# Splitting q one step sooner in a windowed-attention block, with doubled GpSimd buffers

## The diff under test

The split of q moves from step 3 to step 2, and within the step to its end. GpSimd's padded q and its sum get two buffers; the copy of q into the padded buffer comes ahead of the step's exponentials on ScalarE, and VectorE's copy stays behind them. TensorE's v product waits for the latter copy. Weight pieces go 3, 2, nine times 1, and 3 to a turn (before, 2 a turn), through three staging buffers in place of four.

```diff
-Q_SPLIT_AT = 3
+Q_SPLIT_AT = 2
+PIECES_AT = [3, 2] + [1] * (TURNS - 3) + [3]
...
-        qpad = sb("qpad", [P, PADW, PADW])
-        conv = [sb(f"conv{b}", [P, N]) for b in range(2)]
-        conv_pool, tap = sb("conv_pool", [P, N]), sb("tap", [P, N])
+        qpad = sb("qpad", [P, 2, PADW, PADW])
+        conv_room = sb("conv_room", [P, 3 * N])
+        conv = [conv_room[:, N * b:N * (b + 1)] for b in range(2)]
+        conv_pool, tap = [sb(f"conv_pool{b}", [P, N]) for b in range(2)], conv_room[:, 2 * N:3 * N]
...
-        stage = [t[:, 0:PIECE] for t in (*z, r, sq)]
+        stage = [t[:, 0:PIECE] for t in (z[1], r, sq2)]
...
                 if n == 0:
-                    pe.wait_ge(a_q, t.t + 1)
+                    pe.wait_ge(a_qp, t.t + 1)
...
+            def copy_q_pool(t):
+                act.wait_ge(p_q, t.t + 1)
+                if t.t >= 2:
+
+                    act.wait_ge(g_conv, ALL_TURNS[t.t - 1].pool0())
+                act.activation(qpad[:, t.t % 2, 2:2 + WR, 2:2 + WR], win(front[:, 0:N]), ACT.Identity, bias=col("bq", t.head)).then_inc(a_q, 1)
+
             def copy_q(t):
-                act.wait_ge(p_q, t.t + 1)
                 if t.t >= 1:
 
                     act.wait_ge(v_qs, 2 * t.t)
-                src = win(front[:, 0:N])
-                act.activation(padded(2 * QROW + 2), src, ACT.Identity, bias=col("bq", t.head)).then_inc(a_qp, 1)
-                if t.t >= 1:
-
-                    act.wait_ge(g_conv, t.pool0())
-                act.activation(qpad[:, 2:2 + WR, 2:2 + WR], src, ACT.Identity, bias=col("bq", t.head)).then_inc(a_q, 1)
+                act.activation(padded(2 * QROW + 2), win(front[:, 0:N]), ACT.Identity, bias=col("bq", t.head)).then_inc(a_qp, 1)
...
+                if t and k == Q_AT:
+                    copy_q_pool(t)
                 if 0 <= s < UNITS:
                     exps(s)
                 if t and k == Q_AT:
...
-                if t and k == Q_SPLIT_AT:
-                    q_split(t)
                 if ended(s - TURN_LAG):
                     invert_sums((s - TURN_LAG) // 2)
                     scale_attended((s - TURN_LAG) // 2)
...
                     next_feat(b, p)
+                if t and k == Q_SPLIT_AT:
+                    q_split(t)
...
-                    pool.wait_ge(v_conv, t.conv0())
+                elif t.t >= 2:
+
+                    pool.wait_ge(v_conv, ALL_TURNS[t.t - 1].conv0())
...
-                for n in range(PER_TURN * t.t, min(PER_TURN * (t.t + 1), len(pieces))):
+                for n in range(sum(PIECES_AT[:t.t]), sum(PIECES_AT[:t.t + 1])):
                     split_piece(n)
```

More of the change, by code:

```diff
@@ L290, in build @@
         both = lambda name, shape, dt=F32: [sb(f"{name}{w}", shape, dt) for w in (1, 2)]
-        tsum = sb("tsum1", [P, TM]), relu[0][:, :, :].rearrange("p a n -> p (a n)")
+        tsum = conv_room, relu[0][:, :, :].rearrange("p a n -> p (a n)")
         tsum_hi, tsum_lo = both("tsum_hi", [P, TM], F32R), both("tsum_lo", [P, TM], F32R)
@@ L316, in build @@
         s_gate, v_gate = sem("sync_waited"), sem("vector_waited")
-        s_stage = [sem(f"weights_staged{b}") for b in range(4)]
+        s_stage = [sem(f"weights_staged{b}") for b in range(3)]
         g_split_hi, g_split = sem("weights_hi_done"), sem("weights_split")
@@ L349, in win, with tap_of @@
             return ap.rearrange("p (a b) -> p a b", a=WR)
-        def tap_of(k):
-            return qpad[:, k // 5:k // 5 + WR, k % 5:k % 5 + WR]
+        def tap_of(t, k):
+            return qpad[:, t.t % 2, k // 5:k // 5 + WR, k % 5:k % 5 + WR]
         def padded(a):
@@ L376, in build @@
                 pieces.append((src[:, c:c + PIECE], fl[0][:, c:c + PIECE], fl[1][:, c:c + PIECE]))
-        PER_TURN = -(-len(pieces) // (TURNS - 3))
+        assert sum(PIECES_AT) == len(pieces)
         @block.sync
@@ L466, in _ @@
             load_x(2, 0)
-            for n in range(PER_TURN):
+            for n in range(PIECES_AT[0]):
                 load_piece(n)
@@ L485, in _ @@
                     load_x(t.g, t.head + 1)
-                for n in range(PER_TURN * (t.t + 1), min(PER_TURN * (t.t + 2), len(pieces))):
+                for n in range(sum(PIECES_AT[:t.t + 1]), sum(PIECES_AT[:t.t + 2])):
                     load_piece(n)
@@ L763, in tap_product @@
                 k = TAPS - ACT_TAPS + n
-                act.activation(win(tap_act[n % 2][:, :]), tap_of(k), ACT.Copy, scale=col("dw", t.head * TAPS + k)).then_inc(a_tap, 1)
+                act.activation(win(tap_act[n % 2][:, :]), tap_of(t, k), ACT.Copy, scale=col("dw", t.head * TAPS + k)).then_inc(a_tap, 1)
             def copy_k(t, n):
@@ L877, in _ @@
             dve.memset(ones[:, :], 1.0).then_inc(s_set, 1)
-            dve.memset(qpad[:, :, :], 0.0).then_inc(s_set, 1)
+            dve.memset(qpad[:, :, :, :], 0.0).then_inc(s_set, 1)
             dve.memset(qps[:, :], 0.0).then_inc(s_set, 1)
@@ L922, in q_split @@
                 dve.wait_ge(g_conv, t.pool_end())
-                dve.tensor_tensor(q_total, q_total, conv_pool[:, :], ALU.add).then_inc(v_conv, 1)
+                dve.tensor_tensor(q_total, q_total, conv_pool[t.t % 2][:, :], ALU.add).then_inc(v_conv, 1)
                 dve.wait_ge(v_conv, t.conv0() + t.conv_steps)
@@ L1084, in _ @@
                     next_feat(b, p)
+                if t and k == Q_SPLIT_AT:
+                    q_split(t)
                 for part in LN0_VEC.get(s, ()):
                     if part == "add0":
-                        dve.wait_ge(g_split, len(pieces))
                         add_proj(0, 0)
@@ L1128, in conv_taps @@
                     pool.wait_ge(s_setv, 1)
-                else:
-                    pool.wait_ge(v_conv, t.conv0())
+                elif t.t >= 2:
+                    pool.wait_ge(v_conv, ALL_TURNS[t.t - 1].conv0())
                 for kind, n in t.pool_order:
@@ L1134, in conv_taps @@
                         k = t.dve_taps + n
-                        out, w = tap if n else conv_pool, col("dw", t.head * TAPS + k)
-                        pool.tensor_tensor(win(out[:, :]), tap_of(k), w.unsqueeze(2).broadcast_to([P, WR, WR]), ALU.mult).then_inc(g_conv, 1)
+                        out, w = tap if n else conv_pool[t.t % 2], col("dw", t.head * TAPS + k)
+                        pool.tensor_tensor(win(out[:, :]), tap_of(t, k), w.unsqueeze(2).broadcast_to([P, WR, WR]), ALU.mult).then_inc(g_conv, 1)
                         if n:
                             pool.wait_ge(g_conv, done + t.added_by("own", n) - 1)
-                            pool.tensor_tensor(conv_pool[:, :], conv_pool[:, :], tap[:, :], ALU.add).then_inc(g_conv, 1)
+                            pool.tensor_tensor(conv_pool[t.t % 2][:, :], conv_pool[t.t % 2][:, :], tap[:, :], ALU.add).then_inc(g_conv, 1)
                     else:
@@ L1143, in conv_taps @@
                         pool.wait_ge(g_conv, done + t.added_by("act", n) - 1)
-                        pool.tensor_tensor(conv_pool[:, :], conv_pool[:, :], tap_act[n % 2][:, :], ALU.add).then_inc(g_conv, 1)
+                        pool.tensor_tensor(conv_pool[t.t % 2][:, :], conv_pool[t.t % 2][:, :], tap_act[n % 2][:, :], ALU.add).then_inc(g_conv, 1)
             def split_piece(n):
```

## The program it belongs to

```python
# per window of 14x14 (N = 196 positions), 4 heads in cascade
for i in range(4):
    feat = chunk[i] if i == 0 else feat + chunk[i]
    q, k, v = split(Wqkv[i] @ feat + bqkv[i])          # 16, 16, 64 rows
    q = depthwise_conv_5x5(q, Wdw[i]) + bdw[i]         # 25 taps, zero padding
    attn = softmax(q.T @ k * 16 ** -0.5 + bias[i])     # 196 x 196
    feat = v @ attn.T
x = layernorm(x + Wproj @ relu(concat(feats)) + bproj)
out = layernorm(x + Wfc2 @ gelu(Wfc1 @ x + b1) + b2)
```

## Where the time went without the edit

| | |
|---|---|
| time, median of 3 runs | 533.71 us (531.47 to 534.29) |
| the profiled execution: time, span of its slowest core | 531.86 us, 530.0 us |
| TensorE busy (matmul) | 478.9 us, 90% |
| VectorE busy | 322.0 us, 61% |
| ScalarE busy | 298.2 us, 56% |
| GpSimd busy | 291.0 us, 55% |
| granted TensorE clock, slowest core | 0.969 |

### One profiled run, no edit

One profiled execution on the slowest core, in us unless ns is written; L12 is line 12 of the kernel. 1 busy time (PEld: TensorE's weight loads), 2 busy tenths in 40 slices (PEclk: granted clock), 3 DMA queues, 4 the chain that ended last, 5 costly groups with the idle time before them and its releaser, 6 DMA issues.

```text
span 530.0 us, 8978 instructions; the slowest of 8 cores (524.6 to 530.0 us)
## 1 busy us (share of the span) xinstructions
PE 478.9 (90%) x2868; PEld 415.9 (78%) x2868; DVE 322.0 (61%) x865; ACT 298.2 (56%) x625; POOL 291.0 (55%) x360
## 2 busy tenths in 40 slices
PE   4588888888789879999999999999999999999981
PEld 3488777777678779998888888888888888888981
DVE  8889999998799782364344536444743564252443
ACT  4479889898789664543544354435434443544540
POOL 5888888886555214554455454546453644454541
PEclk9689999999899999999999999999999999999995
DMA  8645454554223513011002101110200020001010
GB/s 206 155 110 117 108 151 119 106 118 99 49 70 78 137 41 78 1 40 41 0 2 69 40 0 40 39 40 1 74 5 24 1 61 1 0 1 39 2 41 22
DMA packets 33676, 30.85 MB, mean 58 GB/s; under 512 B 5499, under 2 KB 27899, under 8 KB 33629
## 3 DMA queue, kind: packets, MB, share of 16 engines
q1 hardware_dynamic: 33629, 30.27, 22.8%
HBM read 16.15 MB, written 6.89 MB: 43 GB/s over the span
## 4 chain that ended last, share of the span: by engine, by line
PE 70%; DVE 15%; DMA 4%; ACT 4%; issue 3%; SPq 1%; POOL 1%; DVEq 0%; ACTq 0%
PE bank L678 27%; PE bank L691 26%; DVE conv L913 5%; PE bank L629 3%; DVE nscore L955 3%; PE bank L598 3%; DMA room<-room 3%; PE bank L530 2%; PE bank L655 2%; PE bank L568 2%; ACT prob L795 2%; PE bank L581 1%; PE bank L658 1%; DVE room L940 1%; SPq L452 1%
## 5 line engine op out<-in xcount | busy, mean ns | idle before, releaser
L1191 POOL TENSOR_TENSOR room<-x_in,h_hi 128x504 fp32r<-128x504 f32 (+2 forms) x112 | 140.3, 1253 | 158.2 <-ACT x_in L841 81.2
L838 ACT ACTIVATE h_hi<-bank,vecs 128x504 fp32r<-128x504 f32 (+2 forms) x112 | 72.1, 644 | 172.9 <-PE bank L678 172.8
L691 PE MATMUL bank<-h_hi,w2h 128*128 128x504 f32 (+2 forms) x224 | 82.9, 370 | 0.1
L691 PE MATMUL bank<-room,w2h 128*128 128x504 f32 (+2 forms) x224 | 82.9, 370 | 0.0
L691 PE MATMUL bank<-h_hi,w2l 128*128 128x504 f32 (+2 forms) x224 | 82.8, 370 | 0.0
L841 ACT ACTIVATE x_in<-bank,vecs 128x504 f32<-128x504 f32 (+2 forms) x112 | 71.2, 636 | 0.0
L598 PE MATMUL bank<-vt,probt 98*98 98x98 f32 x576 | 62.8, 253 | 0.0
L795 ACT ACTIVATE prob<-nscore,nmax 98x196 f32<-98x196 f32 x144 | 57.9, 453 | 4.0 <-DVE nmax L955 3.0
L678 PE MATMUL bank<-room,w1h 128*128 128x504 f32 x192 | 59.9, 393 | 0.0
L598 PEld LDWEIGHTS bank<-vt,probt 98*98 98x98 f32 x576 | 56.8, 170 | 0.0
L568 PE MATMUL bank<-room 128*98 128x392 f32 x72 | 31.3, 435 | 27.2 <-DVE nmax L955 17.0
(11 more groups left out here) (122 smaller groups left out, 926.0 us busy)
## 6 DMA issues: line engine op xcount, KB each, us to landing
x_in<-in_xa SPq DMA_DIRECT2D x12, 294.0 KB, 3.9
room<-room SPq DMA_DIRECT2D x24, 147.0 KB, 2.5
room<-room SPq DMA_DIRECT2D x36, 98.0 KB, 2.0
relu_d<-relu SPq DMA_DIRECT2D x18, 147.0 KB, 3.5
proj_in<-relu_d SPq DMA_DIRECT2D x9, 168.0 KB, 2.8
y<-in_xr SPq DMA_DIRECT2D x9, 168.0 KB, 2.9
out<-r SPq DMA_DIRECT2D x9, 168.0 KB, 2.4
y<-in_xr SPq DMA_DIRECT2D x6, 196.0 KB, 3.0
```

Of the source, the lines that this page charges most:

```text
L691: mm = pe.matmul(acc[c][:, 0:T], w[:, f, c * P:(c + 1) * P], x[:, (p * FB + f) % HRING, 0:T], start=f == 0 and n == 0, stop=f == FB - 1 an ...
L838: act.activation(h_hi[:, b % HRING, 0:T], hid[f % 2][:, 0:T], ACT.Gelu, bias=col("b1", f)).then_inc(a_g, 1)
L1191: pool.tensor_tensor(h_lo[:, b % HRING, 0:T], h_f[b % 3][:, 0:T], h_hi[:, b % HRING, 0:T].bitcast(F32), ALU.subtract).then_inc(g_hl, 1)
```

## Timing with the edit

Change in run time: +2.7%.

The changed kernel took 547.68 us (median of 4 runs, 546.74 to 548.06) against 532.79 us of the kernel before, timed beside it: a ratio of 1.0272, with a 95% interval of 1.0241 to 1.0303. The profiled execution took 548.01 us, with a span of 546.2 us on its slowest core and a granted clock of 0.974 there (before: 0.969 on the slowest).

The account below looks back on a forecast made before the run. The prediction took VectorE as nearly full in the attention stage, so work ahead of its scores read delays TensorE. From 533.7 us it added 11 and 2 and took off 5, giving 541.5 us, range 529 to 549 us.

Parts of the forecast that it names:

- VectorE's copy of q behind the exponentials: Attention stage: VectorE's copy ends at 133.4 us against a first tap at 132.72; 0.2 us a turn counted, 2 us in all.
- The split delays the next scores: Attention stage: the split ahead of VectorE's step 3 read starts TensorE's scores some 1.0 us later, about 11 us over 11 turns.
- the first loss: Attention stage: TensorE's later scores from the split put ahead of VectorE's read, about 11 us over 11 turns.
- The exponentials' wait for the q product: ScalarE, attention stage: exponentials started at 131.01 us, but behind GpSimd's copy must wait for the q product, ended at 131.75.
- The 5 us given back on TensorE's wait for the stacked q: TensorE, attention stage: 5 us taken as recovered of 10.1 us in five waits, the longest 3.9.
- The start: First turn: three weight pieces may hold GpSimd; no size given.
- strongest way to the other side: Attention stage: TensorE's room hides the later read, all 10.1 us of q waits go: about 526 us; over 0.5% faster, chance 0.23.

## Afterwards

### Why the direction was right, and half of the size missing

The main cause of the slowdown is the place of the split in VectorE's order. Put ahead of the scores read, 1.6 us of additions and casts hold that read up, TensorE may not start the next scores until it is done, and it stands idle 0.89 us (ahead of 111.69 us in the trace of the kernel after); VectorE then waits for TensorE. The turn grows by 0.87 us with this move and not that of the copies, and with the split alone put back the kernel took 537.37 us (ratio 1.0102), where the change as a whole has 1.0272. The second cause is VectorE's copy of q behind the exponentials, 0.51 us a turn; with GpSimd's and VectorE's copies of q alone put back behind the exponentials, VectorE's first, the kernel took 541.50 us (ratio 1.0172). The third is the start, where the moved split meets GpSimd's third weight piece: with two pieces a turn, and nothing else put back, it took 543.33 us (ratio 1.0210).

- *The split delays the next scores.* The prediction put the next scores 1.0 us later in each of 11 turns, from the end of the split plus the read. Measured 0.86 to 0.87 us of period: right in mechanism, a little too large. The scores of one unit to those of the next took 1.84 us before (127.22 to 129.06) and 2.91 with the split moved and the copies not (92.08 to 94.99), 1.07 us more, as forecast; the next interval gave 0.21 us back (2.39 before, 2.18 then).
- *VectorE's copy of q behind the exponentials.* The gap was forecast at 0.6 us, and only 0.2 us of it was counted, since part was to lie under the first loss. Measured 0.51 us, in full and on top of the first: 14.06 us a turn with neither, 14.57 and 14.93 with one, 15.43 with both. So nothing of it lay under the first loss. In the trace VectorE's waits come one behind the other, on an engine busy 13.2 of 14.06 us; that they add for this reason is not shown. This term was too small by 0.3 us a turn, over 3 us in all, and is the first of the two terms that failed.
- *The exponentials' wait for the q product.* The prediction named it as the origin of that loss. What costs is that VectorE's copy stands behind them; the wait itself costs the period nothing: with both copies ahead of the exponentials, and the split back, the period was 14.06 us.
- *The 5 us given back on TensorE's wait for the stacked q.* The total shrank, from 10.1 to 3.4 us, but a total of waits is not a cost, and 3.9 us of the 10.1 was the wait of the start, which stays. From the first tap of the third turn to that of the twelfth the kernel before took 126.6 to 130.6 us on its eight cores, median 127.6, where nine turns without such a wait are 126.5 us; the kernel after took 138.9 to 139.3, where they are 138.9. So the median core got back some 0.7 us. The slowest core in the profile of the kernel before, which sets the time and from which the wait was read, is the one that lost most, and there the change took away 3.9 us. That the term came near there is in part luck: it was half of a total, with no turn's loss behind it.
- *The start.* This is the second term that failed, put at nothing: the prediction said that GpSimd's third piece in the first turn may hold it, and put no price on it. In the kernel after VectorE's split of the second turn waits 2.0 to 2.3 us for GpSimd's sum on every core; with two pieces a turn 0.5 to 1.8 us, and in the kernel before at most 0.3. From the second turn's first tap to the third's the median core took 15.8 us before, 16.2 with three pieces and both moves undone, 17.5 with both moves and two pieces, and 20.7 in the kernel after, 4.8 us more than before. Of the 4.8, 1.37 is the longer turn; three pieces without the moves add 0.4, and the rest, some 3 us, comes where the split and the pieces meet: with three pieces the median was 16.8 us with the split put back and 19.7 with the copies put back.

Put together on the slowest cores of the two profiled executions (span 530.0 and 546.2 us): nine periods at 1.37 us, 12.3 us, less 3.9 us given back; 4.7 us from the second turn's first tap to the third's; 0.5 us ahead of that, and 2.6 us behind the twelfth turn's first tap, where that turn's own split falls and no run takes the rest apart. The sum is 16.2 us; the difference of the medians is 14.9 us. The forecast was 7.8 us (its terms, 533.7 + 11 + 2 - 5, make 541.7 and not the 541.5 that it gave). What it lacked is the start and over 3 us of the copies. With both moves undone a rest of 1.8 us (ratio 1.0033, interval from 1.0003) stays; no run took it apart.

The prediction's strongest way to the other side, that TensorE had room for a later read, fails on the timeline: in the kernel before, VectorE's read ended at 128.61 us and the next scores began at 129.06, so 0.45 us could hide there, and the split is 1.6 us long. The end of that read in the trace:

```profile
128.53 0.08 DVE L955 DVE_READ_ACCUMULATOR2_ANT nmax<- 98x1 f32 x1
```

In the Trainium skill, "Trainium Architecture — The Big Picture", section "Inside one NeuronCore", it says that each engine has an instruction stream of its own and that the engines meet only through semaphores. This trace agrees: no engine's busy time grew by more than 2.2 us, and of the 1.37 us that a turn became longer 1.12 are VectorE's waits for the streams of TensorE and ScalarE.

### What to carry to other kernels

Moving a step "sooner" in an engine that runs in program order moves it ahead of something: find what it passes, and who waits for that. Here q came 0.6 us earlier to a transfer that mostly arrived in time, and a read that TensorE needed every step came 1.6 us later. Price a wait by what the period loses against a turn without it, not by the total in the table of waits. Do not count one loss as hidden under another without a row that shows it: here the two added up to the hundredth. And price the start apart from the turns that repeat: here it cost some 3 us beyond the longer turn.

### What the runs showed of the hardware that was not expected

Undisturbed turns repeat to about 0.01 us (14.06 us in three kernels, with one weight piece beside them on GpSimd or two), and the two losses, 0.87 and 0.51 us alone, are 1.37 us together.

In the kernel after, the q product behind the stall on GpSimd's sum shows the lower level of TensorE's clock. Its timeline:

```profile
25.50 0.42 PE L571 MATMUL bank<-room 128*98 128x392 f32 x1 [1.70 <-DVE nmax L961]
...
27.38 0.65 PE L571 MATMUL bank<-room 128*98 128x392 f32 x1 [0.79 <-DVE nmax L961]
...
30.55 0.37 DVE L929 TENSOR_TENSOR bank<-bank,conv_pool 128x196 f32<-128x196 f32 x1 [2.31 <-POOL conv_pool L1148]
...
32.33 0.64 PE L571 MATMUL bank<-room 128*98 128x392 f32 x1 [1.46 <-DVE nmax L961]
...
34.75 2.22 PE L533 MATMUL bank<-x_in,wq 128*128 128x196 f32 x6
```

The same product took 1.19 us in the turn shown above, where the granted clock was 1.00; over 27 to 41 us of this start it was 0.65 in the mean, a mix of 1.2 and 2.4 GHz. The clock fell ahead of the stall: the scores took 0.42 us at 25.50, after a wait of 1.70 us, and 0.65 at 27.38, after one of 0.79. In the kernel before it fell at the same scores (0.42 us at 24.73, 0.65 at 26.61), but had risen again by 29.79 us (0.42), and the q product of that turn took 1.19 us (at 31.08 us). That the wait of 1.46 us at the scores kept the clock low is not shown. Nor is the clock lower over the start as a whole: over 8 to 45 us it was 0.86 in the mean on this core, and 0.82 on the slowest core of the kernel before.
